# A feed-forward stage in one pass over groups of four token tiles, with the residual's rows loaded one step ahead and the value products moved inside a step

**Profile.** One profiled execution on the slowest core, in us unless ns is written; L12 is line 12 of the kernel. 1 busy time (PEld: TensorE's weight loads), 2 busy tenths in 40 slices (PEclk: granted clock), 3 DMA queues, 4 the chain that ended last, 5 costly groups with the idle time before them and its releaser, 6 DMA issues.

```text
span 1749.0 us, 30792 instructions
## 1 busy us (share of the span) xinstructions
PE 1610.1 (92%) x8920; PEld 998.8 (57%) x8921; DVE 1106.4 (63%) x2276; ACT 985.5 (56%) x1906; POOL 398.7 (23%) x751
## 2 busy tenths in 40 slices
PE   4999999999999999998759999999999999999997
PEld 2433333333333333333248888888877888888885
DVE  6999999999999999998224344434343434343442
ACT  1788888888888888887623333333332333333332
POOL 4244444434444444442210000000000000000000
PEclk9999999999999999999979999999999999999999
DMA  4454554555455455546553111111127212121211
GB/s 140 137 169 149 185 182 143 176 178 171 145 186 179 147 172 178 176 132 212 181 224 145 37 48 36 45 39 38 46 86 294 79 54 72 54 66 54 65 61 36
DMA packets 153248, 215.10 MB, mean 123 GB/s; under 512 B 10496, under 2 KB 80128, under 8 KB 150592
## 3 DMA queue, kind: packets, MB, share of 16 engines
q1 hardware_dynamic: 147872, 196.78, 35.2%
q0 software_dynamic: 5280, 17.11, 2.4%
HBM read 102.11 MB, written 59.57 MB: 92 GB/s over the span
## 4 chain that ended last, share of the span: by engine, by line
PE 80%; ACT 11%; issue 5%; DVE 2%; DMA 1%; POOL 1%; SPq 0%; POOLq 0%; DVEq 0%; ACTq 0%
PE v_bank L857 22%; PE o_bank L906 21%; PE o_bank L764 13%; PE a_bank L750 12%; ACT probs L598 9%; PE a_bank L724 6%; PE v_bank L724 4%; PE v_bank L737 1%; PE v_bank L801 1%; DVE maxes L956 1%; ACT qparts L641 1%; DMA x_res<-in_x 1%; PE v_bank L806 0%; PE a_bank L784 0%; DMA qst<-pad_row 0%
## 5 line engine op out<-in xcount | busy, mean ns | idle before, releaser
L956 DVE TENSOR_REDUCE maxes<-v_bank 128x1 f32<-128x512 f32 x1024 | 642.1, 679 | 32.8 <-PE v_bank L737 32.6
L598 ACT ACTIVATE probs<-a_bank 128x512 f32<-128x512 f32 x1024 | 529.9, 610 | 119.7 <-PE a_bank L750 114.8
L750 PE MATMUL a_bank<-qst,kst 64*128 64x512 f32 x1024 | 372.5, 447 | 58.4 <-ACT probs L598 58.4
L906 PE MATMUL o_bank<-down_sb,act_t 128*128 x1584 | 412.1, 402 | 2.1 <-issue 2.1
L737 PE MATMUL v_bank<-kst,qst 64*128 64x512 f32 x1024 | 387.9, 464 | 20.7 <-DMA qst<-pad_row 14.6
L857 PE MATMUL v_bank<-up_sb,f_lnt 128*128 x1584 | 402.2, 403 | 4.1 <-issue 2.2
L750 PEld LDWEIGHTS a_bank<-qst,kst 64*128 64x128 f32 x1024 | 169.8, 185 | 299.1 <-ACT probs L598 191.7
L857 PEld LDWEIGHTS v_bank<-up_sb,f_lnt 128*128 128x128 f32 x1584 | 294.8, 190 | 75.0 <-issue 9.3
L906 PEld LDWEIGHTS o_bank<-down_sb,act_t 128*128 128x128 f32 x1584 | 288.2, 188 | 62.7 <-issue 3.0
L764 PE MATMUL o_bank<-probs,vt 128*32 128x512 f32 x2048 | 273.5, 606 | 0.0
L1087 DVE TENSOR_TENSOR leaky<-v_bank,half_h 128x512 f32<-128x512 f32 x132 | 91.4, 692 | 253.4 <-ACT half_h L698 253.4
(11 more groups left out here) (94 smaller groups left out, 1222.4 us busy)
## 6 DMA issues: line engine op xcount, KB each, us to landing
kst<-kparts SPq DMA_DIRECT2D x96, 256.0 KB, 4.3
qst<-qparts SPq DMA_DIRECT2D x96, 256.0 KB
rows_in<-sorted_rows SPq DMA_DIRECT2D x66, 258.0 KB, 2.7
up_t<-w_parts SPq DMA_DIRECT2D x32, 512.0 KB, 3.4
down_t<-w_parts SPq DMA_DIRECT2D x32, 512.0 KB, 3.5
down_sb<-down_t SPq DMA_DIRECT2D x8, 2048.0 KB, 13.0
partial<-y_out SPq DMA_DIRECT2D x33, 256.0 KB, 2.9
part_in<-partial SPq DMA_DIRECT2D x33, 256.0 KB, 3.4
```

The costliest lines, as they stand in the source:

```text
L598: nc.scalar.activation(probs[:, q % 4, j, :], a_slot(it, s, j)[0][:, :], ACT.Exp, scale=SCALE).then_inc(a_read, 1)
L750: nc.tensor.matmul(bank[:, :], kst[top:top + HALF, slot, hp, c * P:(c + 1) * P], qst[top:top + HALF, slot, hp, :], start=True, stop=True). ...
L906: last = nc.tensor.matmul(y_bank[:, :], act_t[:, a, k, :], down_sb[:, place, w, k, :], start=(k == 0 and (a, w) == PRODUCTS[0]), stop=(k = ...
L956: nc.vector.reduce_max(maxes[:, score_slot(r, s), n:n + 1], v_slot(it, s, j)[0][:, :], AX.X).then_inc(v_read, 1)
```

**Old kernel.**

| what | value |
|---|---|
| median of 3 runs | 1752.27 us (1751.07 to 1752.4) |
| the profiled execution | 1750.81 us, span 1749.0 us, granted clock 0.988 |
| PE busy, 60 to 460 us and 900 to 1300 us | 368.0 of 400 us and 397.3 of 400 us |
| VectorE busy, the same | 373.0 and 159.7 us |
| ScalarE busy, the same | 340.9 and 138.9 us |
| DMA rate, the same | 166 and 64 GB/s |

**Computes.**

```python
def xattn(q, k, v):            # 8 heads over the rows of a batch, 16 rows each
    qk = jnp.einsum('bdm,bdn->bmn', qh, kh) * scale
    sm = jax.nn.softmax(qk, axis=-1)
    return jnp.einsum('bmn,bcn->bcm', sm, vh)

def ffn(x, w_router, w_fc, w_proj):
    probs = jax.nn.softmax(x_flat @ w_router.T, axis=-1)
    top_idx, top_weight = argmax(probs), its probability
    h = jnp.einsum('nd,ehd->enh', x_flat, w_fc)
    a = jnp.square(jnp.where(h >= 0, h, 0.5 * h))
    expert_out = jnp.einsum('enh,edh->end', a, w_proj)
    return top_weight * (expert_out of the chosen expert)

x = x + xattn(layernorm(x), ctx, ctx)
x = x + ffn(layernorm(x), w_router, w_fc, w_proj)
```

**Change tried.** The feed-forward stage goes once over the tiles. Five tiles (the singles, around the place where the expert changes) run as before, with rows stationary, in four chunks of the hidden width, their sums kept in five banks. The other 28 tiles run in seven groups of four: weights are the stationary side of `up`, 512 rows stream, and the activations come out with the hidden width on the partitions, so that they need no turn. Weights come in pieces: two chunks are loaded during attention, the other chunks and then 112 blocks of 512 KB for each of `up` and `down` stream in during the stage, eight blocks ahead. In the attention stage the residual's rows are loaded one step ahead, and the value products stand between the second and third pair of scores.

```diff
+    SINGLES, QUADS, PER = 5, 7, 4
+    BLOCKS = QUADS * HB
+    UNITS = CHUNKS * SINGLES
+    AHEAD = 2
+    STREAM = 8
+    PIECES = NE * NCH
+    EARLY = 12
+    ACTS = 5
...
+    up_t = nc.dram_tensor("up_t", (NE, HB, P, 2 * KC * P), F32, kind="Internal").ap()
+    down_t = nc.dram_tensor("down_t", (NE, CHUNKS, P, 2, NCH, M), F32, kind="Internal").ap()
...
+        w_buf.append(sb2("w_buf2", [P, NE * NCH * 2 * KC * P], F32R))
+        rows_in = sb2("rows_in", [P, SINGLES + 2 * PER, ROW], F32)
+        f_ln = sb2("f_ln", [P, 2, M], F32)
+        f_single = sb2("f_single", [P, 2, KC, SINGLES * P], F32R)
+        f_even = sb2("f_even", [P, 2, KC, PER * P], F32R)
...
+        t_bank, y_bank = v_bank[0:3], [*a_bank, o_bank, v_bank[3]]
+        f_odd = f_single[:, :, :, 0:PER * P]
...
+        def flip_of_quad(n):
+            if n % HB % 3 == 2 and n % HB < 3 * PER:
+                return (n // HB + 2, n % HB // 3) if n // HB + 2 <= QUADS else None
+            return None
+        T_ORDER = [("flip", 0, 0)]
+        for c in range(CHUNKS):
+            for i in range(SINGLES):
+                if c == 0 and i + 1 < SINGLES:
+                    T_ORDER.append(("flip", 0, i + 1))
+                T_ORDER.append(("up", 0, c * SINGLES + i))
+                if i:
+                    T_ORDER.append(("turn", 0, c * SINGLES + i - 1))
+            T_ORDER.append(("turn", 0, c * SINGLES + SINGLES - 1))
+            if c == 2:
+                T_ORDER += [("flip", 1, t) for t in range(PER)]
+        for n in range(BLOCKS):
+            T_ORDER.append(("up", 1, n))
+            if flip_of_quad(n):
+                T_ORDER.append(("flip", *flip_of_quad(n)))
...
-                if has(it - 1):
-                    if not isinstance(it, int) or it > 1:
-                        sp.wait_ge(v_read, v_through(it - 1, 2, MORE))
-                    sp.dma_start(x_res[:, :], x[it - 1]).then_inc(res_loaded, 16)
...
+                    if it > 0:
+                        sp.wait_ge(v_read, v_through(it, 2, MORE))
+                    sp.dma_start(x_res[:, :], x[it]).then_inc(res_loaded, 16)
                     store_weights(it, 1)
-                if isinstance(it, int) and NB - 4 <= it < NB:
-                    sp.wait_ge(w_stored[0], 16 * it)
-                    load_up(0, (it - NB + 4) // 2, it % 2)
...
+                if EARLY <= it < EARLY + 2 * PIECES:
+                    n = it - EARLY
+                    sp.wait_ge(w_stored[n // PIECES], 16 * it)
+                    e, k = n // NCH % NE, n % NCH
+                    if n < PIECES:
+                        sp.dma_start(up_chunk(w_buf[0])[:, e, k, :, :, :].rearrange("p w k n -> p (w k n)").bitcast(F32),
+                                     up_t[e, k]).then_inc(chunk_loaded[0], 16)
+                    else:
+                        sp.dma_start(down_chunk(w_buf[1])[:, e, :, k, :].bitcast(F32),
+                                     down_t[e, 0][:, :, k, :]).then_inc(chunk_loaded[1], 16)
...
+            def load_up_block(n):
+                if n < STREAM:
+                    sp.wait_ge(g2_done, 3 * SINGLES)
+                else:
+                    sp.wait_ge(t_filled, t_count(("up", 1, n - STREAM)))
+                sp.dma_start(up_blocks(w_buf[2])[:, n % STREAM, :, :, :].rearrange("p w k n -> p (w k n)").bitcast(F32),
+                             up_t[bass.ds(experts[n // HB + 1], 1), n % HB].rearrange("e p n -> (e p) n")).then_inc(
+                                 up_loaded[n % STREAM], 16)
+            def load_down_block(n):
+                if n < STREAM:
+                    sp.wait_ge(t_filled, t_count(("up", 0, UNITS - 1)))
+                else:
+                    sp.wait_ge(g2_done, UNITS + n - STREAM + 1)
+                sp.dma_start(down_blocks(w_buf[0])[:, n % STREAM, :, :].bitcast(F32),
+                             down_t[bass.ds(experts[n // HB + 1], 1), n % HB // NCH, :, :, n % NCH, :].rearrange(
+                                 "e p w n -> (e p) w n")).then_inc(down_loaded[n % STREAM], 16)
+            for c in range(1, CHUNKS):
+                sp.wait_ge(t_filled, t_count(("up", 0, c * SINGLES - 1)))
+                for e in range(NE):
+                    load_down_chunk(c, e)
+                if c == 1:
+                    load_quad(1)
+                if c + 1 < CHUNKS:
+                    sp.wait_ge(g2_done, c * SINGLES)
+                    for e in range(NE):
+                        load_up_chunk(c + 1, e)
+            for n in range(BLOCKS):
+                if n % HB == 0 and n // HB + 2 <= QUADS:
+                    load_quad(n // HB + 2)
+                load_up_block(n)
+                if n >= AHEAD:
+                    load_down_block(n - AHEAD)
+            for n in range(BLOCKS - AHEAD, BLOCKS):
+                load_down_block(n)
...
+            def halve(u):
+                entry = up_entry(u)
+                sc.wait_ge(t_filled, t_count(entry))
+                nc.scalar.activation(half_h[:, u % 2, :], t_slot(entry)[0][:, :], ACT.Copy,
+                                     scale=0.5).then_inc(half_done, 1)
+            def square(u):
+                sc.wait_ge(t_read, t_count(up_entry(u)))
+                rest_ready(sc, u - 2)
+                nc.scalar.activation(act[:, u % 2, :], leaky[:, u % 2, :], ACT.Square).then_inc(act_done, 1)
+            def round_turned(u):
+                entry = ("turn", 0, u)
+                sc.wait_ge(t_filled, t_count(entry))
+                wait(sc, g2_done, u - ACTS + 1)
+                nc.scalar.activation(act_t[:, u % ACTS, HI, :], t_slot(entry)[0][:, :], ACT.Copy).then_inc(a_hi_done, 1)
...
+            def round_block(u):
+                sc.wait_ge(act_done, u + 1)
+                sc.wait_ge(g2_done, u - ACTS + 1)
+                nc.scalar.activation(act_t[:, u % ACTS, HI, :], act[:, u % 2, :], ACT.Copy).then_inc(a_hi_done, 1)
...
+                        if j == 2 and has(it):
+                            product(it, s)
                         if a_exists(it, s, j):
                             shift(it, r, s, j)
                         if v_exists(it, s, j):
                             score(it, r, s, j)
                     more_for_scalar(it, s)
-                    if has(it):
-                        product(it, s)
                     more_for_vector(it, r, s)
...
+            def up_single(u):
+                c, i = u // SINGLES, u % SINGLES
+                expert = expert_of_tile(i)
+                bank, before = t_slot(("up", 0, u))
+                wait(pe, t_read, before)
+                if c == 0:
+                    pe.wait_ge(t_read, t_count(("flip", 0, i)))
+                if i == 0:
+                    chunk_ready(pe, 2 * c)
+                weights = up_chunk(w_buf[2 * c % 3])
+                for k in range(KC):
+                    for a, w in ((HI, HI), (LO, HI), (HI, LO)):
+                        last = nc.tensor.matmul(bank[:, :].rearrange("p (b n) -> p b n", b=NCH),
+                                                f_single[:, a, k, i * P:(i + 1) * P],
+                                                weights[:, expert, :, w, k, :],
+                                                start=(k == 0 and (a, w) == (HI, HI)),
+                                                stop=(k == KC - 1 and (a, w) == (HI, LO)))
+                last.then_inc(t_filled, 1)
+            def turn(u):
+                bank, before = t_slot(("turn", 0, u))
+                pe.wait_ge(act_done, u + 1)
+                wait(pe, t_read, before)
+                transposed(act[:, u % 2, :], bank, t_filled)
...
+            def up_block(n):
+                q = n // HB + 1
+                bank, before = t_slot(("up", 1, n))
+                pe.wait_ge(t_read, before)
+                if n % HB == 0:
+                    pe.wait_ge(t_read, t_count(("flip", q, PER - 1)))
+                pe.wait_ge(up_loaded[n % STREAM], 16 * (n // STREAM + 1))
+                weights = up_blocks(w_buf[2])
+                for k in range(KC):
+                    for w, a in ((HI, HI), (HI, LO), (LO, HI)):
+                        last = nc.tensor.matmul(bank[:, :], weights[:, n % STREAM, w, k, :], features(q)[:, a, k, :],
+                                                start=(k == 0 and (w, a) == (HI, HI)),
+                                                stop=(k == KC - 1 and (w, a) == (LO, HI)))
+                last.then_inc(t_filled, 1)
+            def down_block(n):
+                q, u = n // HB + 1, UNITS + n
+                rest_ready(pe, u)
+                pe.wait_ge(down_loaded[n % STREAM], 16 * (n // STREAM + 1))
+                weights = down_blocks(w_buf[0])
+                for t in range(PER):
+                    tile = tile_of(q, t)
+                    if n % HB == 0:
+                        pe.wait_ge(y_done, tile - len(y_bank) + 1)
+                    for a, w in ((HI, HI), (HI, LO), (LO, HI)):
```

(293 more changed lines are left out.)

286 lines of the change are left out of this document (110 added, 176 removed).

**Effect.** New time over old: 0.9533, so faster.

The changed kernel takes 1670.25 us (median of four runs, 1668.48 to 1670.61) against 1751.67 us for the kernel before (median of four); the ratio is 0.9533 (0.9517 to 0.9550). The prediction was 1671 us.

| stretch | before, us | after, us | difference |
|---|---|---|---|
| start to the last batch's residual add | 875.5 | 867.1 | -8.4 |
| from there to the first flip | 13.4 | 14.5 | +1.1 |
| first flip to the end of the last matmul | 849.8 | 774.8 | -75.0 |
| from there to the end | 10.3 | 12.1 | +1.7 |

A forecast was written before the change was run, and what follows sets the result against it. The prediction took TensorE to bound the feed-forward stage and VectorE attention. Savings of 64 (transposes), 9 (residual's rows) and 12 (products), less 4 given back, made 81 us, so 1671 us, between 1648 and 1692 us.

The forecast's parts named there:

- 145 sets of four transposes fewer: Feed-forward stage: 198 sets of transposes go down to 33 flips and 20 turns, at 0.44 us each, 64 us off the path.
- not a third: Feed-forward stage: ScalarE and VectorE were taken as busy about a third of it, so their work stays hidden.
- The step that failed: Attention: value products in the middle of a unit split the longest gap between scores, counted as 12 us saved.
- VectorE is the bound of attention: Attention: VectorE, busy 373.0 of 400 us, was taken as the bound, with idle time ending at TensorE's scores and transposes.
- The residual's rows: Border of the stages: rows loaded a step ahead save 5 us at the last batch and some 4 us in steps before.
- What is given back: New tables, the load of the first rows behind them and the scatter of four last tiles cost about 4 us.
- The strongest other way: Feed-forward weight blocks: waits of 0.9 us per step, 101 us in all, ending at 1772 us; slower was given 0.04.

**Why the time was right and one of its terms was not.**

**The cause of the gain: transposes, 60 to 64 of 81 us.** The prediction took the feed-forward stage as bound by TensorE, with as many matmuls as before and 145 sets of four transposes fewer at 0.44 us, 64 us. That held. The number and pace of matmuls stayed (12 in 2.80 us), TensorE has no wait in the middle of the stage, and when transposes without any reader were put back ahead of every block and flip, the kernel took 1729.2 us for 1670.25 us, and the stage 59.8 us more. Nothing of ScalarE's or VectorE's work that went with the turns was needed to bring the time back (VectorE was in fact 40% busy there, not a third): it is TensorE's own time that was saved. The 4 us between 59.8 and 64 do not speak against the price. Among the blocks a set put back cost 0.44 us again: a block took 6.04 us for 5.60, and one with a flip 6.90 for 6.03. But the first nine flips, of the five singles and the first group of four tiles, stand where TensorE waits for rows from VectorE, and sets added there cost little: the stretch from the first flip to the first block became 1.3 us longer, and not 9 x 0.44 = 4.0.

**What the prediction left out of that stage: the border between two passes, 7 us, and the loop's turns, 4 us.** The stage became 75.0 us shorter, not 64. The kernel before went over the tiles twice, and at the start of the second pass it had nothing to put between the first tile's dependent operations. TensorE's timeline of the kernel before at that place:

```profile
1305.25 0.60 PE L724 MATMUL v_bank<-ident,f_ln 128*128 128x128 f32 x4
...
1310.13 5.84 PE L906 MATMUL o_bank<-down_sb,act_t 128*128 x24 [1.04 <-issue]
1315.81 2.96 PE L857 MATMUL v_bank<-up_sb,f_lnt 128*128 x12
1320.93 0.66 PE L724 MATMUL a_bank<-ident,act 128*128 128x128 f32 x4 [2.15 <-ACT act L705]
1321.35 4.60 PE L857 MATMUL v_bank<-up_sb,f_lnt 128*128 x12
...
1328.02 0.66 PE L724 MATMUL a_bank<-ident,act 128*128 128x128 f32 x4 [1.64 <-ACT act L705]
```

Two tiles' work lies between the flips at 1305.25 and 1337.36 us. At the usual 12.52 us a tile it would take 25.0 us; it took 32.1. Of the 7.1 us, 4.8 are the three waits in brackets, and most of the rest is the row at 1321.35 us, twelve matmuls that took 4.44 us to the next start where others of the kernel take 2.80 to 2.90: the granted clock was 0.86 from 1315 to 1327 us and 1.00 after it. One pass has no such border. The prediction counted operations and did not look at the places where the loop begins again.

There were more such places. The loop of the kernel before holds six tiles, and where it turns, the profile shows a wait of TensorE for nothing but issue:

```profile
990.05 0.60 PE L724 MATMUL v_bank<-ident,f_ln 128*128 128x128 f32 x4
...
994.20 3.06 PE L857 MATMUL v_bank<-up_sb,f_lnt 128*128 x12 [0.31 <-issue]
...
1003.14 0.60 PE L724 MATMUL v_bank<-ident,f_ln 128*128 128x128 f32 x4
```

Eight times in the stage the flips lie 13.0 to 13.1 us apart, as here, and not 12.52, which makes 4.3 us; the changed kernel has no loop in this stage. Then 64 + 7.1 + 4.3 = 75.4 us stand against the 75.0 measured. This sum is worked out from the timelines and not tested by a run, and smaller losses at the beginning and the end of the stage, of both signs, are left out of it.

**The step that failed: 12 us for the products in the middle of a unit.** It rested on "VectorE is the bound of attention", read from its busy share of 93%, and on its idle time, which ended at TensorE's scores. Both readings misled, and the move was worth nothing. With the products put back at the end of the unit the kernel took 1668.3 us for 1670.25, the same. The step from one batch to the next was 25.45 us with the products in the middle and 25.46 us with them at the end. And when each maximum of the changed kernel was taken over half of its columns, which shortened VectorE's reductions by 8.4 us in each step, the step was 25.39 us. Here VectorE was 93% busy and still only ran along. Taking ScalarE's exponentials over half of their columns, 7.3 us less a step, did shorten the step, by 1.1 us: a chain that holds ScalarE's exponentials set the step, and a second limit, which may be VectorE, stood about 1 us behind. What the move won at one place it lost at another. With the products at the end TensorE waited 48.2 us in 700 us for exponentials ahead of shifted scores; with them in the middle 6.2 us there, but 45.2 us ahead of the products, for ScalarE to empty the bank that they accumulate in. Neither was shortened in the kernel before, but its chain of waits had said as much: the rows go from products (L764) to shifted scores (L750) to exponentials (L598) and back, and hardly through VectorE. A piece of it (start us, us, what):

```profile
410.78 0.99 PE o_bank L764 x8
411.78 0.59 PE v_bank L724 x4
412.36 0.44 PE a_bank L750
412.83 0.61 ACT probs L598
413.48 0.49 PE a_bank L750
...
414.69 1.00 PE o_bank L764 x8
```

**The residual's rows: 9 us expected, 8 us measured.** With only this load put back into the step that uses it, the kernel took 1678.2 us for 1670.25 us. The gain lies where the prediction put it, at the last batch and in the steps before: the last four steps took 28.90, 25.35, 24.67 and 21.30 us in the kernel before and 25.46, 24.96, 23.85 and 16.78 us in the changed one, 9.2 us less. The mechanism was only half told. In the kernel before the load came late because it stood in the SyncE queue right behind 2 MB of weights. The queue's timeline, the DMA issues and VectorE's timeline of the kernel before at the last batch:

```profile
864.99 0.58 SPq L375 DMA_DIRECT2D up_sb<-up_t  x1
865.61 1.14 SPq L348 DMA_DIRECT2D x_res<-in_x  x1
```

```profile
up_sb<-up_t SPq DMA_DIRECT2D x1, 2048.0 KB, 9.5
...
x_res<-in_x SPq DMA_DIRECT2D x1, 256.0 KB, 9.8
```

```profile
875.48 0.69 DVE L976 TENSOR_TENSOR row<-v_bank,x_res 128x512 f32<-128x512 f32 x1 [6.07 <-DMA x_res<-in_x]
```

The rows landed after 9.8 us, 0.9 us after the weights, where the median of this load over the kernel is 3.8 us; in the three steps before, each with 2 MB of weights issued ahead of it too, it took 9.4 to 10.4 us. The Trainium skill (DMA: Bandwidth & Descriptors, section "Queues, rings and completion order") says that each DMA engine takes up a queue's descriptors in order; the trace agrees, 256 KB took as long as the 2 MB issued 0.6 us ahead of them. In the changed kernel the load, issued a step ahead, took 3.4 us at most, and no add waited for it.

**What is given back: 4 us expected, 2.8 us measured.** The first flip comes 1.1 us later after the last residual add, and the stretch behind the last matmul, which ends with the scatter of the last four tiles, is 1.7 us longer. How much of each is the new tables, the rows or the scatter was not measured.

**The strongest other way did not happen.** The fear was that 1 MB of weights for each block of 5.6 us would not arrive in time, going by 2 MB in 13.0 us. Pieces of 512 KB landed in 4.3 and 4.4 us with others in flight, and none was waited for between 1040 and 1640 us, where the DMA queues moved 196 GB/s.

So the sum came out at 81 us, but as 75 + 8 - 3 and not as 64 + 9 + 12 - 4: stalls at a border and at loop turns that were left out, and a gain in attention that never was there, have cancelled. That the total was met within 1 us is luck; what was right is the price of the transposes and the place and size of the residual's wait.

**What to carry to other kernels.**

Where one engine has no idle time, count its instructions: transposes that a change of the stationary side makes needless come off at their own pace, and putting bare ones back measures them, where they do not fall into waits. A busy share of 93% did not name the bound here; shorten that engine's work and look at the step, or follow the chain of waits. Before a saving is counted, look also at the borders of loops and passes, where little overlapped here and the granted clock fell.

**What the hardware showed that was not expected.**

TensorE's clock was a part of the cost at the border of the stages too. While TensorE idled for 11.6 us ahead of the first flip of the changed kernel the granted clock was 0.50, that is 1.2 GHz; from 881.5 to 892 us it was 0.62 on average, and the first twelve matmuls took 4.61 us from their start to the next start, where 2.80 is usual; from 892 us it was 1.00, 2.4 GHz. The Trainium skill (TensorE: Matmul & The Clock Gate, section "What's actually happening") says that the throttled state is the default and activity releases it; these rows agree.

Halving an exponential's columns from 512 to 256 saved 0.228 us of 0.612. The Trainium skill (ScalarE: Activation LUTs, section "What ACT_TABLE_LOAD costs") gives 186 ns plus 0.833 ns for each column with immediate scale and bias, so 0.613 and 0.399 us. The trace agrees at 512 columns, with 0.612 us; at 256 it had 0.384 us, 0.015 less than that.
